# Eight layers on eight cores: weight folds, key and value projections and the last job of TensorE in another order

## The chip, the cores and the metric

One Trainium2 chip, all 8 of its NeuronCores. The cores share nothing: core c computes 128 of the 256 rows of batch c // 2, and all run the same program on their own data. Cores 0 to 3 are one die, 4 to 7 the other. The metric is the device time of one execution in microseconds (us), which is that of the slowest core.

## The reference

Four blocks, each an attention and a feed-forward part, each added to x through a gate tanh(g):

```python
x = x + tanh(g_xattn[0]) * L0_xattn(ctx, layernorm(x))  # top-76 mask of ctx Wq (ctx Wk)^T, sigmoid of it, symmetrised
x = x + tanh(g_ffn[0])   * L0_ffn(layernorm(x))         # 16 experts of width 176, top 6, and a shared one of 352
x = x + tanh(g_xattn[1]) * L1_xattn(layernorm(x), ctx)  # "latent": 16 heads, low-rank queries and keys
x = x + tanh(g_ffn[1])   * L1_ffn(layernorm(x))         # "ternary": weights rounded to -1, 0, 1 by their mean size
x = x + tanh(g_xattn[2]) * L2_xattn(layernorm(x), ctx, ctx)  # "shared": 4 groups of keys for 16 heads
x = x + tanh(g_ffn[2])   * L2_ffn(layernorm(x))         # "lora": dense, and top 2 of 8 adapters
x = x + tanh(g_xattn[3]) * L3_xattn(layernorm(x), ctx)  # "causal"
x = x + tanh(g_ffn[3])   * L3_ffn(layernorm(x))         # "adapter": top 2 of 8
```

x is (4, 256, 256), ctx is (4, 256, 64), all float32. The quantiser of the ternary part takes mean(|w|) over each whole weight matrix before any sign can be known.

## The kernel before

Each engine has one hand-written program, and the engines meet at semaphores. PSUM has 8 banks. `all_fills()` lists every filling of every bank in order; `begin(key)` on TensorE (PE) waits until the bank's previous filling was read (`drained`), `end` marks the bank `filled`, and `wait_filled` / `wait_drained` are the readers' side. Readers are ScalarE (ACT: `evacuate`) and VectorE (DVE). An engine never overtakes within its own program, so the order in which a program is written sets the order of the work; an evacuation that stands in front of an ACT loop holds up everything behind it.

The span falls into these stages:

- **Start and folds (0 to 33 us).** SyncE (SP) issues all loads in one queue: `start`, `tables`, `first`, `wkr1`, four `mix1` and four `wq1`, then seven expert groups (`in_experts`), then, after the PE filled `fold mixed 3`, `w12` (1408 KB) and `w3T`, the ternary weights. DVE runs ten rounds of max and replace on two 128x256 tiles (L699 to L711) to find each row's 76th value; it starts when `first` has landed. PE meanwhile multiplies the latent layer's weights together (`fold_keys` L1019, `fold_mixed` L1040, `fold_mix` L1052, `fold_query` L1062, `fold_gather` L1072); each result is copied out by ACT. The `graph` transposes (L1134) need DVE's mask; DVE then adds them to x (L727), and the norm, `turn("moe")` (L976) and the router (L1145) follow. `keep_busy(n, bank)` (L1080) is n matmuls of ones whose result nobody reads.
- **Experts (33 to 69).** For each of seven groups PE makes two products (`up`, L1155) and one (`down`, L1168). Ahead of the last group stands `weight_means(0)` (L1177), which waits for ACT's two sums of |w12| (`weight_sums`, L502), and these wait for the load of `w12`.
- **Latent attention (69 to 98).** Four items of four heads. Per item: scores, row maximum (DVE L800), exponentials (ACT L543), transposes (`turned`, L1225), row sums (L1261) and values (L1273), output (L1291). Between the scores of items 1 and 2 stand the queries of items 2 and 3 (L1305) and three `fold_out` (L1030).
- **Ternary (98 to 110).** Ahead of its `turn` PE centres two weights (L1009).
- **Shared attention (110 to 135).** As the latent one, with scores at L1246 and maxima at L808. The causal layer's key and value projections, which need only ctx, are put here: `causal_keys(0)` (L1203) ahead of its `turn`, `causal_keys(1)` and `causal_values` (L1211) between the scores of items 1 and 2. ACT copies them out (L522, and L411 into V) behind the exponentials of item 0.
- **Lora, causal attention, adapter (135 to 171).** `job` routes: logits, maximum, exponential, top 2, weighted rows, transposed (`mixed`), last product `y`. In the adapter the transposes of the weighted rows and of the weights go into one bank, and two products (L1413, L1414) end it. DVE adds y (L675), SP stores.

A float32 matmul stands in the profile as two records; `x16` is eight matmuls.

Of the kernel before, what the change touches and what calls it, by code (L numbers as in the profile page):

```python
# [19 lines left out]
ACT = mybir.ActivationFunctionType  # L20
# [31 lines left out]
FIRST_TURN = {"shared": 2, "causal": 4}  # L52
# [3 lines left out]
def attention_fills(phase):  # L56
# [5 lines left out]
    more = []  # L62
    if phase == "latent":
        more = [(6, (phase, "q", 2)), (7, (phase, "q", 3))] + [(4 + n, ("fold", "out", n)) for n in range(1, 4)]
    order = s[0] + s[1] + more + s[2] + t[0] + s[3] + t[1] + v[0] + t[2] + v[1]
# [3 lines left out]
def all_fills():  # L69
# [7 lines left out]
    order += [(4, ("graph", 0)), (0, ("fold", "gather", 3)), (3, ("moe", "turn", 0)), (7, ("moe", "router", 0))]  # L77
# [11 lines left out]
    order += [(0, ("centred", "wq", 0)), (1, ("centred", "ra", 0)), (7, ("ternary", "turn", 0))]  # L89
    order += [(k, ("ternary", "up", k)) for k in range(3)] + [(3, ("ternary", "y", 0))]  # L90
    order += [(0, ("centred", "wb", 0)), (6, ("k3", 0)), (7, ("shared", "turn", 0)), (5, ("k3", 1)), (4, ("v3", 0))]
    order += attention_fills("shared")
    order += [(7, ("lora", "turn", 0)), (6, ("lora", "down", 0)), (3, ("centred", "dr", 0)),
              (5, ("lora", "mixed", 0)), (4, ("lora", "y", 0))]
    order += [(7, ("causal", "turn", 0)), (6, ("causal", "q", 0))] + attention_fills("causal")
    order += [(7, ("adapter", "turn", 0)), (6, ("adapter", "down", 0)), (5, ("adapter", "mixed", 0)),
# [17 lines left out]
def build(nc, a, out):  # L114
    with ExitStack() as ctx:
# [150 lines left out]
        tanh1_ready, exp_ready, weighted = sem("tanh1_ready"), sem("exp_ready"), sem("weighted")  # L266
# [140 lines left out]
        def _(act):  # L407
# [46 lines left out]
            for i in range(2):  # L454
                wait_filled(act, "sim", i)
            act.wait_ge(bank_read, 1)
            for i in range(2):
                last = act.activation(sg[:, i, :], sim[i], ACT.Tanh, scale=0.5 / HD)
            last.then_inc(tanh_edges, 1)
            act.wait_ge(tanh_edges, 2)  # L460
            act.activation(sg, sg, ACT.Copy, bias=1.0).then_inc(edges_ready, 1)
# [9 lines left out]
            mixed_out(0)  # L471
            mixed_out(1)
            mix_out(0)
            folded_out(0)
# [12 lines left out]
            folded_out(3)  # L487
# [1090 lines left out]
```

## Time and profile before

| | us |
|---|---|
| median of 3 runs (lowest, highest) | 173.61 (172.78, 174.58) |
| the profiled execution, whole | 173.33 |
| its span on the slowest core, core 0 | 171.1 |
| spans of cores 1 to 7 | 168.6, 170.9, 168.5, 168.0, 169.4, 167.7, 167.4 |
| mean granted TensorE clock, cores 0 to 7 | 0.962, 0.985, 0.965, 0.980, 0.984, 0.975, 0.982, 0.982 |
| busy share on core 0: PE, DVE, ACT, POOL | 91%, 55%, 38%, 8% |

A span runs from the first to the last instruction of a core; the execution has 2.2 us around the longest of them. Times below are from the span's start. PE's busy share includes the matmuls of ones. A granted clock of 1.00 is 2.4 GHz and one of 0.50 is 1.2 GHz; a value between them is a stretch with both.

### The profile page before, as it was taken

What the parts mean: (1) busy time and instruction counts of PE and PEld (TensorE: products, weight loads), DVE (VectorE), ACT (ScalarE), POOL (GpSimd) and SP (SyncE); (2) the same over time, 40 slices, a digit from 0 to 9 for tenths busy, and PEclk for the clock granted to TensorE, in tenths of its full rate; (3) what the DMA queues carried; (4) which work ended last, traced back from release to release, by engine and by line L of the source; (5) the groups of instructions that cost most, each with busy time, mean ns of one, the idle gap of its engine ahead of it and who ended that gap; (6) DMA issues with size and microseconds to landing.
All of it is one profiled execution on the core that took longest, in us unless ns stands there. A gap on an engine that the chain in (4) does not pass through costs nothing.

```text
span 171.1 us, 3329 instructions; the slowest of 8 cores (167.4 to 171.1 us)
## 1 busy us (share of the span) xinstructions
PE 155.9 (91%) x1282; PEld 123.4 (72%) x1282; DVE 94.8 (55%) x263; ACT 64.5 (38%) x184; POOL 14.3 (8%) x43
## 2 busy tenths in 40 slices
PE   7949898899999999899999989995999999899983
PEld 6727554799999987685767679873788777778671
DVE  0399942254523357855997551344577542788441
ACT  2333574321111074249771021039541022596020
POOL 2420010500000000400000010000000011210010
PEclk9987999999999999999999999999569999999996
DMA  4899999999999998791000000000000000000000
GB/s 110 249 309 318 321 354 336 334 345 330 352 313 337 212 395 293 156 256 49 4 0 0 6 0 0 0 0 4 0 0 4 0 0 0 6 0 4 0 2 31
DMA packets 6383, 23.24 MB, mean 136 GB/s; under 512 B 712, under 2 KB 2464, under 8 KB 5600
## 3 DMA queue, kind: packets, MB, share of 16 engines
q1 hardware_dynamic: 6368, 23.03, 42.6%
q8 instruction: 10, 0.16, 0.4%
q14 instruction: 5, 0.04, 0.1%
HBM read 22.90 MB, written 0.13 MB: 135 GB/s over the span
## 4 chain that ended last, share of the span: by engine, by line
PE 67%; DVE 15%; ACT 6%; issue 5%; DMA 3%; POOL 2%; SPq 1%; DVEq 0%; ACTq 0%; POOLq 0%
PE PS L1155 11%; PE PS L1080 5%; PE PS L1225 5%; PE PS L1168 5%; PE PS L1246 4%; PE PS L1370 3%; DMA first<-in_first 3%; PE PS L1261 3%; PE PS L1062 2%; PE PS L1305 2%; PE PS L1294 2%; PE PS L1279 2%; ACT less L502 2%; DVE arena L750 2%; PE PS L1241 2%
## 5 line engine op out<-in xcount | busy, mean ns | idle before, releaser
L1080 PE MATMUL PS<-ones 128*128 128x128 f32 x134 | 23.0, 306 | 1.1 <-DVE absum L683 1.1
L1155 PE MATMUL PS<-XT,WE 128*128 128x128 f32 x200 | 23.7, 276 | 0.0
L1155 PEld LDWEIGHTS PS<-XT,WE 128*128 128x128 f32 x200 | 23.2, 192 | 0.2
L1080 PEld LDWEIGHTS PS<-ones 128*128 128x128 f32 x134 | 19.3, 209 | 5.0 <-issue 3.7
L543 ACT ACTIVATE WE<-PS,NM,RS 128x256 f32<-128x256 f32 x32 | 17.6, 577 | 5.0 <-DVE NM L802 2.7
L808 DVE TENSOR_REDUCE NM<-PS 128x2 f32<-128x512 f32 x16 | 10.0, 684 | 10.4 <-PE PS L1246 10.4
L1225 PE MATMUL PS<-tables,WE 128*128 128x128 f32 x96 | 14.4, 295 | 1.0 <-ACT WE L543 0.6
L1225 PEld LDWEIGHTS PS<-tables,WE 128*128 128x128 f32 x96 | 11.9, 152 | 2.6 <-ACT WE L543 1.0
L818 DVE COPY WE<-PS 128x512 f32<-128x512 f32 x20 | 13.0, 675 | 1.5 <-PE PS L1225 1.5
L411 ACT ACTIVATE WE<-PS 128x512 f32<-128x512 f32 (+3 forms) x13 | 6.3, 494 | 18.6 <-PE PS L1225 8.8
L1168 PE MATMUL PS<-WE,early 128*128 128x256 f32 x50 | 12.2, 383 | 0.2 <-DVE early L785 0.2
L772 DVE SCALAR_TENSOR_TENSOR gated<-early,PS 128x512 f32<-128x512 f32 (+2 forms) x7 | 4.4, 630 | 13.4 <-ACT early L508 9.7
L508 ACT ACTIVATE early<-PS 128x512 f32<-128x512 f32 (+2 forms) x7 | 3.9, 551 | 21.1 <-PE PS L1155 21.1
L353 POOL TENSOR_TENSOR RS<-MV,eps 128x1 f32<-128x1 f32 x8 | 1.7, 210 | 119.6 <-DVE MV L648 119.6
L1168 PEld LDWEIGHTS PS<-WE,early 128*128 128x128 f32 x50 | 9.0, 190 | 1.7 <-DVE early L785 0.6
L1246 PE MATMUL PS<-arena,WE 32*128 32x256 f32 x64 | 7.6, 429 | 2.1 <-ACT V L411 1.8
L543 ACT ACTIVATE WE<-PS,NM 128x256 f32<-128x256 f32 x16 | 7.4, 486 | 4.1 <-DVE NM L808 4.0
L1246 PEld LDWEIGHTS PS<-arena,WE 32*128 32x128 f32 x64 | 5.0, 201 | 3.9 <-ACT V L411 2.2
L800 DVE TENSOR_REDUCE NM<-PS 128x4 f32<-128x1024 f32 (+1 forms) x5 | 5.0, 1006 | 3.9 <-PE PS L1241 3.9
L411 ACT ACTIVATE XT<-PS 128x256 f32<-128x256 f32 x6 | 2.3, 384 | 12.7 <-PE PS L999 10.3
L543 ACT ACTIVATION_READ_ACCUMULATOR WE<-PS,NM,RS 128x1 f32 x32 | 6.9, 217 | 0.0
L646 DVE BATCH_NORM_STATS2 BN<-first 128x6 f32<-128x256 f32 x8 | 3.4, 428 | 6.1 <-DMA first<-in_first 5.8
(211 smaller groups left out, 263.3 us busy)
## 6 DMA issues: line engine op xcount, KB each, us to landing
WE<-in_experts SPq DMA_DIRECT2D x5, 1536.0 KB, 29.1
arena<-in_out SPq DMA_DIRECT2D x4, 640.0 KB, 19.2
arena<-in_mix SPq DMA_DIRECT2D x4, 576.0 KB, 10.1
arena<-in_wq SPq DMA_DIRECT2D x4, 512.0 KB, 13.0
arena<-in_w SPq DMA_DIRECT2D x1, 1408.0 KB, 30.2
WE<-in_experts SPq DMA_DIRECT2D x1, 1152.0 KB, 17.0
WE<-in_experts SPq DMA_DIRECT2D x1, 768.0 KB, 37.7
arena<-in_w3T SPq DMA_DIRECT2D x1, 640.0 KB, 30.0
```

What stands on the lines that cost most here:

```text
L411: last = act.activation(dst, src(PS[:, bank, :]), ACT.Copy)
L543: last = act.activation(PR[:, n, k * S:(k + 1) * S], PS[:, bank, i * S:(i + 1) * S], ACT.Exp, bias=NM[:, n, k:k + 1], scale=1.0 if phase = ...
L800: link(dve.tensor_reduce(maximum, PS[:, at:at + banks, :].rearrange("p x (i s) -> p (x i) s", i=2), AX, ALU.max, negate=True))
L808: dve.tensor_reduce(NM[:, n, 2 * x:2 * x + 2], PS[:, bank, :].rearrange("p (i s) -> p i s", i=2), AX, ALU.max, negate=True).then_inc(raw_m ...
L818: dve.tensor_copy(by_pair(n, x), pair_in_bank(PS[:, bank, :])).then_inc(drained[bank], 1)
L1080: mm(PS[:, bank, 0:P], ones[:, :], ones[:, :], start=True, stop=True)
L1155: last = mm(PS[:, bank, f * P:(f + 1) * P], w[:, c, f * P:(f + 1) * P], XT[:, c, :], start=c == 0, stop=c == 1)
L1168: last = mm(PS[:, bank, 0:D], H[:, g % 2, f * P:(f + 1) * P], E_d[g][:, f, :], start=c0 + f == 0, stop=c0 + f == CH0 - 1)
L1225: last = pe.transpose(PS[:, bank, (2 * t + i) * P:(2 * t + i + 1) * P], PR[:, n, at:at + P], ident[:, :])
L1246: last = mm(at, (q3 if causal else XTP)[rows, j, :], keys, start=not causal, stop=not causal or i == 1, tile_position=(PAD * a, 0))
L1261: mm(PS[wide * e:wide * (e + 1), bank, at:at + P], DEN[:, n, j:j + 1].to_broadcast([P, wide]), ident[:, :], start=True, stop=True)
L1370: last = mm(PS[:, bank, at:at + P], w12[:, 2 * m + c, (2 * k + f) * P:(2 * k + f + 1) * P], XT[:, c, :], start=c == 0, stop=c == 1)
```

## The change

No work is added to or taken from the computation; of 67 filler matmuls 57 are left, and these parts change place:

- `first` is loaded ahead of `tables`.
- At the start ACT copies the keys out ahead of the two tanh of the graph layer, and puts these between the `mixed` copies. PE has 1 filler in place of 3 ahead of `fold_mixed(0)` and none in place of 2 behind it.
- The graph transposes stand ahead of the last three folds, `turn("moe")` ahead of `fold_gather(3)`, with 3 and 1 fillers in place of 6 and 2.
- Latent: scores of item 2 ahead of the output folds, and waiting only for the queries of item 2. Folds 1 and 2 go to banks 6 and 7 behind those scores, fold 3 to bank 2 behind the scores of item 3. ACT copies folds 1 and 2 behind the exponentials of item 1, fold 3 behind those of item 2.
- `causal_keys(0)` moves ahead of the ternary `turn`, `causal_keys(1)` ahead of the shared one, `causal_values` to the start of the lora job (with 1 filler in place of 3). On ACT the copies move with them; the values are copied behind lora's exponential. The first transposes of the shared layer get 4 fillers in place of 2.
- Adapter: the weights' transpose gets a bank and a wait of its own and goes first, its copy and its product too; DVE's scaling of the rows (L901) moves behind the top-2 step.

```diff
-    order = s[0] + s[1] + more + s[2] + t[0] + s[3] + t[1] + v[0] + t[2] + v[1]
+        queries = [(6, (phase, "q", 2)), (7, (phase, "q", 3))]
+        outputs, last = [(5 + n, ("fold", "out", n)) for n in (1, 2)], [(2, ("fold", "out", 3))]
+    order = s[0] + s[1] + queries + s[2] + outputs + t[0] + s[3] + last + t[1] + v[0] + t[2] + v[1]
...
             sp.dma_start(start[:, :], a["start"]).then_inc(context_loaded, 16)
+            sp.dma_start(first[:, :], a["first"]).then_inc(first_loaded, 16)
             sp.dma_start(tables[:, :], a["tables"]).then_inc(tables_loaded, 16)
-            sp.dma_start(first[:, :], a["first"]).then_inc(first_loaded, 16)
...
             keys_out(0)
             keys_out(1)
-            mixed_out(0)
-            mixed_out(1)
+            act.wait_ge(bank_read, 1)
+            for i in range(2):
+                wait_filled(act, "sim", i)
+                act.activation(sg[:, i, :], sim[i], ACT.Tanh, scale=0.5 / HD).then_inc(tanh_edges, 1)
+                mixed_out(i)
...
                 exponents(phase, 0)
-                if phase == "shared":
-                    causal_keys_out(1)
-                    causal_values_out()
                 if phase == "latent":
                     query_out(2)
                     query_out(3)
-                    output_weights_out(1)
                 exponents(phase, 1)
                 if phase == "latent":
+                    output_weights_out(1)
                     output_weights_out(2)
-                    output_weights_out(3)
                 exponents(phase, 2)
                 if phase == "latent":
+                    output_weights_out(3)
                     turned_out(phase, 1, 1)
...
+                if phase == "lora":
+                    causal_values()
+                    keep_busy(1, FREE)
+                else:
+                    in_wait(phase, 0)
...
                     keep_busy(6, mixed)
+                    pe.wait_ge(chosen_ready, 2)
+                    chosen = begin(phase, "chosen", 0)
+                    end(pe.transpose(PS[0:E3, chosen, 0:P], SC[:, 0:E3], ident[:, :]), phase, "chosen", 0)
+                    begin(phase, "mixed", 0)
                     pe.wait_ge(weighted, 1)
```

PE, end of the folds, before (L1052 is `fold_mix(3)`, the first L1072 `fold_gather(2)`, L1062 `fold_query(3)`, L1134 graph, L976 `turn`, L1145 router):

```order
L1052 MATMUL PS<-tables,hidden 128x128 x2
L1072 MATMUL PS<-tables,less 128x128 x4
L1062 MATMUL PS<-arena,PM 64x256 x4
L1134 MATMUL PS<-tables,early 128x128 x2
L1072 MATMUL PS<-tables,less 128x128 x4
L1080 MATMUL PS<-ones 128x128 x6
L976 MATMUL PS<-tables,XN 128x128 x2
L1080 MATMUL PS<-ones 128x128 x2
L1145 MATMUL PS<-tables,XT 128x16 x2
```

The same place after the change, where each line number is some lines further (L1136 graph, L978 `turn`, L1150 router):

```order
L1136 MATMUL PS<-tables,early 128x128 x2
L1058 MATMUL PS<-tables,hidden 128x128 x2
L1078 MATMUL PS<-tables,less 128x128 x4
L1068 MATMUL PS<-arena,PM 64x256 x4
L1086 MATMUL PS<-ones 128x128 x3
L978 MATMUL PS<-tables,XN 128x128 x2
L1078 MATMUL PS<-tables,less 128x128 x4
L1086 MATMUL PS<-ones 128x128
L1150 MATMUL PS<-tables,XT 128x16 x2
```

Graph has moved ahead of three folds and the `turn` ahead of one, so they no longer stand between DVE's mask and the router.

PE, the latent layer, before (L1305 queries, L1241 scores, L1030 output folds, L1225 transposes of the exponentials):

```order
L1241 MATMUL PS<-KR,WE 128x256 x8
L1305 MATMUL PS<-XT,GQ 128x128 x8
L1030 MATMUL PS<-arena 64x256 x12
L1241 MATMUL PS<-KR,WE 128x256 x4
L1225 MATMUL PS<-tables,WE 128x128 x8
L1241 MATMUL PS<-KR,WE 128x256 x4
L1225 MATMUL PS<-tables,WE 128x128 x8
```

And after (L1246 scores, L1310 queries, L1036 folds, L1230 transposes):

```order
L1246 MATMUL PS<-KR,WE 128x256 x8
L1310 MATMUL PS<-XT,GQ 128x128 x8
L1246 MATMUL PS<-KR,WE 128x256 x4
L1036 MATMUL PS<-arena 64x256 x8
L1230 MATMUL PS<-tables,WE 128x128 x8
L1246 MATMUL PS<-KR,WE 128x256 x4
L1036 MATMUL PS<-arena 64x256 x4
L1230 MATMUL PS<-tables,WE 128x128 x8
```

The scores of item 2 now stand directly behind the queries, two folds ahead of the transposes of item 0, and the third fold ahead of those of item 1.

PE, start of the shared layer, before (L1203 and L1211 are the causal projections, L1423 the turn, L1246 the scores):

```order
L1203 MATMUL PS<-start,wk 128x256 x2
L1423 MATMUL PS<-tables,arena 128x128 x4
L1080 MATMUL PS<-ones 128x128 x2
L1246 MATMUL PS<-arena,WE 128x256 x8
L1203 MATMUL PS<-start,wk 128x256 x2
L1211 MATMUL PS<-wv,start 128x256 x2
L1246 MATMUL PS<-arena,WE 128x256 x4
L1080 MATMUL PS<-ones 128x128 x2
```

And after (L1208 keys, L1429 turn, L1251 scores):

```order
L1208 MATMUL PS<-start,wk 128x256 x2
L1429 MATMUL PS<-tables,arena 128x128 x4
L1086 MATMUL PS<-ones 128x128 x2
L1251 MATMUL PS<-arena,WE 128x256 x12
L1086 MATMUL PS<-ones 128x128 x4
```

The scores of three items now follow one another, as in the causal layer, and no projection stands between them.

## Rows read from the trace of the kernel before

**Rows 1.** The page's first line: the span of the slowest core.

```profile
span 171.1 us, 3329 instructions; the slowest of 8 cores (167.4 to 171.1 us)
```

**Rows 2.** Timeline, core 0: start us, length us, engine, line, tiles [idle before <-releaser].

```profile
11.10 1.74 PE L1019 MATMUL PS<-kvT,arena 64*64 64x256 f32 x16 [2.68 <-ACT kvT L411]
...
28.98 0.48 DVE L727 SCALAR_TENSOR_TENSOR first<-PS,CA,first 128x256 f32<-128x256 f32 x1 [5.35 <-PE PS L1134]
...
32.60 0.59 PE L1145 MATMUL PS<-tables,XT 128*128 128x16 f32 x4
```

**Rows 3.** The `w12` load (L316) on core 7: its issue, and us to landing.

```profile
L316 SPq DMA_DIRECT2D arena<-in_w x1: 606/606/606, 23.6 to 23.6; - x1
...
DMA to landing us min/median/max: 34.3/34.3/34.3
```

**Rows 4.** Timeline, core 7, last expert groups.

```profile
57.90 1.48 ACT L502 ACTIVATE less<-arena 128x1536 f32<-128x1536 f32 x1
...
61.13 0.30 PEld L1177 LDWEIGHTS PS<-absum,ones 128*128 128x128 f32 x2 [0.85 <-ACT less L502]
```

**Rows 5.** Timeline, core 0, last expert groups.

```profile
63.26 0.38 PE L1177 MATMUL PS<-absum,ones 128*128 128x2 f32 x2 [0.24 <-ACT less L502]
```

**Rows 6.** Timeline, core 0, latent attention.

```profile
77.17 3.00 PE L1030 MATMUL PS<-arena 128*64 128x256 f32 x24
...
77.70 0.66 ACT L411 ACTIVATE WE<-PS 128x256 f32<-128x256 f32 x2
...
80.11 1.13 PE L1241 MATMUL PS<-KR,WE 64*128 64x256 f32 x8
...
81.41 1.23 DVE L800 TENSOR_REDUCE NM<-PS 128x4 f32<-128x1024 f32 x1 [2.04 <-PE PS L1241]
...
81.63 1.14 PE L1225 MATMUL PS<-tables,WE 128*128 128x128 f32 x8 [0.39 <-ACT PM L411]
...
83.77 1.09 PE L1225 MATMUL PS<-tables,WE 128*128 128x128 f32 x8
...
87.54 0.66 PE L1261 MATMUL PS<-tables,DEN 128*64 128x128 f32 x8 [0.20 <-DVE DEN L814]
```

**Rows 7.** A group of the page: xcount | busy us, mean ns | idle, releaser.

```profile
L543 ACT ACTIVATE WE<-PS,NM,RS 128x256 f32<-128x256 f32 x32 | 17.6, 577 | 5.0 <-DVE NM L802 2.7
```

**Rows 8.** Timeline, core 0: the ternary turn, and causal keys.

```profile
100.36 0.44 PE L976 MATMUL PS<-tables,XN 128*128 128x128 f32 x2
...
111.16 1.13 PE L1203 MATMUL PS<-start,wk 64*128 64x256 f32 x4
```

**Rows 9.** Timeline, core 0: the additions around shared attention, and its scores.

```profile
109.55 0.48 DVE L675 SCALAR_TENSOR_TENSOR first<-PS,CA,first 128x256 f32<-128x256 f32 x1 [1.76 <-PE PS L1378]
...
113.57 1.26 PE L1246 MATMUL PS<-arena,WE 32*128 32x256 f32 x16 [0.24 <-ACT WE L411]
...
118.55 1.13 PE L1246 MATMUL PS<-arena,WE 32*128 32x256 f32 x8 [1.80 <-ACT V L411]
...
135.39 0.48 DVE L675 SCALAR_TENSOR_TENSOR first<-PS,TG,first 128x256 f32<-128x256 f32 x1 [0.86 <-PE PS L1294]
```

**Rows 10.** A stretch, core 0: busy us by engine, PEclk, DMA share, GB/s.

```profile
122.00:126.00 4.00, 4.00 (x18) 3.17 (x18) 2.40 (x5) 1.57 (x7) 0.00 (x0) 0.50 0.00 0
```

**Rows 11.** Timeline, core 6, DVE: additions that begin and end the shared stage.

```profile
109.32 0.48 DVE L675 SCALAR_TENSOR_TENSOR first<-PS,CA,first 128x256 f32<-128x256 f32 x1 [1.76 <-PE PS L1378]
...
131.97 0.48 DVE L675 SCALAR_TENSOR_TENSOR first<-PS,TG,first 128x256 f32<-128x256 f32 x1 [0.86 <-PE PS L1294]
```

**Rows 12.** Timeline, core 0, causal attention: first scores, last addition.

```profile
145.31 2.00 PE L1246 MATMUL PS<-arena,WE 32*128 32x256 f32 x24
...
161.72 0.48 DVE L675 SCALAR_TENSOR_TENSOR first<-PS,TG,first 128x256 f32<-128x256 f32 x1 [0.86 <-PE PS L1294]
```

**Rows 13.** Timeline, core 0, end of the adapter job.

```profile
167.64 0.69 PE L1414 MATMUL PS<-WE,early 8*128 8x256 f32 x2
168.46 0.48 DVE L675 SCALAR_TENSOR_TENSOR first<-PS,GR,first 128x256 f32<-128x256 f32 x1 [2.18 <-PE PS L1414]
```

More of the change, by code:

```diff
@@ L50 @@
 PAD = 32
-FIRST_TURN = {"shared": 2, "causal": 4}
+FIRST_TURN = {"shared": 4, "causal": 4}
 LAYER = {"latent": 0, "shared": 1, "causal": 2}
@@ L61, in attention_fills @@
     v = [[(6 + n % 2, (phase, "v", n))] for n in range(ITEMS)]
-    more = []
+    queries, outputs, last = [], [], []
     if phase == "latent":
-        more = [(6, (phase, "q", 2)), (7, (phase, "q", 3))] + [(4 + n, ("fold", "out", n)) for n in range(1, 4)]
-    order = s[0] + s[1] + more + s[2] + t[0] + s[3] + t[1] + v[0] + t[2] + v[1]
+        queries = [(6, (phase, "q", 2)), (7, (phase, "q", 3))]
+        outputs, last = [(5 + n, ("fold", "out", n)) for n in (1, 2)], [(2, ("fold", "out", 3))]
+    order = s[0] + s[1] + queries + s[2] + outputs + t[0] + s[3] + last + t[1] + v[0] + t[2] + v[1]
     return order + [(3, (phase, "y", 0))] + t[3] + v[2] + v[3]
@@ L76, in all_fills @@
     order += [(bank, ("fold", name[:-1], int(name[-1]))) for bank, name in folds]
-    order += [(4, ("graph", 0)), (0, ("fold", "gather", 3)), (3, ("moe", "turn", 0)), (7, ("moe", "router", 0))]
+    order += [(5, ("graph", 0)), (0, ("fold", "gather", 3)), (3, ("moe", "turn", 0)), (7, ("moe", "router", 0))]
     for g in range(NG):
@@ L88, in all_fills @@
     order += attention_fills("latent")
[L89 removed]
+    order += [(0, ("centred", "wq", 0)), (1, ("centred", "ra", 0)), (2, ("k3", 0)), (7, ("ternary", "turn", 0))]
     order += [(k, ("ternary", "up", k)) for k in range(3)] + [(3, ("ternary", "y", 0))]
[L91 removed]
+    order += [(0, ("centred", "wb", 0)), (6, ("k3", 1)), (7, ("shared", "turn", 0))]
     order += attention_fills("shared")
[L93 removed]
+    order += [(0, ("v3", 0)), (7, ("lora", "turn", 0)), (6, ("lora", "down", 0)), (3, ("centred", "dr", 0)),
               (5, ("lora", "mixed", 0)), (4, ("lora", "y", 0))]
     order += [(7, ("causal", "turn", 0)), (6, ("causal", "q", 0))] + attention_fills("causal")
[L96 removed]
+    order += [(7, ("adapter", "turn", 0)), (6, ("adapter", "down", 0)), (3, ("adapter", "chosen", 0)),
+              (5, ("adapter", "mixed", 0)),
               (4, ("adapter", "y", 0))]
@@ L453, in _ @@
             gate_factors()
[L454 to L461, printed above, removed]
             def mixed_out(n):
@@ L596, in _ @@
             turn_out("ternary")
+            causal_keys_out(0)
             for k in range(3):
@@ L899, in job @@
                     dve.tensor_tensor(GR[:, :], TG[:, 6:7], RS[:, :], ALU.mult)
-                else:
-                    dve.scalar_tensor_tensor(LR[:, 0:n], rows, RS[:, :], bdr_3[:, 0:n], ALU.mult, ALU.add) \
-                        .then_inc(drained[bank], 1)
                 dve.wait_ge(v_step, steps[0])
@@ L1315, in attention @@
                 scores(phase, 1)
-                if phase == "shared":
-                    causal_keys(1)
-                    causal_values()
                 if phase == "latent":
@@ L1360, in _ @@
             centred("ra", ra_2)
+            causal_keys(0)
             turn("ternary")
```

71 lines of the change are left out of this document (39 added, 32 removed).

## The prediction

> **What bounds the kernel now.** I read the page first, then the chain of waits, then the timeline stage by stage. No engine bounds the whole span of 171.1 us [rows 1]. The program is one dependent chain, and PE carries most of it. So I look in each stage for what PE or the next addition to x waits for last.
>
> At the start, PE's first key fold waits 2.68 us for ACT's copy of kvT, which stands behind the two tanh. DVE has its mask early and then waits 5.35 us for PE's graph transposes, because eight folds stand ahead of them; the router follows at 32.60 [rows 2]. In the experts, the weight means run at 63.26 on core 0 [rows 5]. Core 7 reaches that place sooner and meets another limit: the load of `w12`, issued at 23.6, takes 34.3 us and lands at 57.9 [rows 3]. ACT starts its sums at 57.90, and PE has waited 0.85 us when it comes to the means at 61.13 [rows 4]. So from landing to means are 3.23 us.
>
> In the latent layer DVE waits 2.04 us for the third item's scores, which stand behind three folds [rows 6]. In the shared layer PE waits 1.80 us for ACT's copy of V ahead of the third item's scores, and later runs at a granted clock of 0.50, which is 1.2 GHz [rows 9, 10].
>
> **The start.** Graph moves ahead of three folds: four transposes, four 64-row matmuls of 256 columns and two transposes. Eight recorded transposes take 1.09 us and a fold of the 64-row kind 1.00 (3.00 / 3) [rows 6], so 1.1 + 1.0 + 0.5 = 2.6 us go from ahead of DVE's addition. Of the 2.68 us wait I expect about 1 us gone: the copy no longer stands behind the tanh, but `tables`, from which kvT is made, now lands after `first`. Four fillers go ahead of and behind `fold_mixed(0)`, 0.27 us each at most (1.09 / 4): 0.9 us. The router would come about 4.5 us sooner on core 0.
>
> That can't all arrive. The means can't run before `w12` has landed and ACT has summed it. SP will issue `w12` sooner, since it waits for `fold mixed 3`, but it goes into a queue that is full of expert weights, so I take its landing as unchanged. By core 7's landing the means stand at 57.9 + 3.23 = 61.13, by core 0's own path at 63.26 - 4.5 = 58.8. The metric is that of the slowest core, so I take the later: **-2.1 us** (bounds -2.1 and -4.5). PE will then stand idle for about 61.1 - 58.8 = 2.3 us ahead of the means.
>
> **Latent.** The new order costs something. The queries' copies of items 2 and 3 end together at 78.36, so that of item 2 at about 78.05; PE has finished the queries at 77.2 and now waits 0.85 us, which the folds had covered. Scores 78.1 to 79.1, folds 1 and 2 to 81.1. ACT: four exponentials of 0.55 (17.6 / 32 [rows 7]) from 78.36 to 80.56, then the copies of folds 1 and 2, about 0.6 each, to 81.7. The transposes of item 0 need banks 6 and 7, so the copies: they end at 82.3, where now they end at 82.7 (81.63 + 1.1) [rows 6]. Scores of item 3 to 83.3, fold 3 to 84.3, its copy to 84.9, and only then can the transposes of item 1 write to its bank 2. They start at 83.77 now [rows 6], so they are 1.15 us late. About 0.45 of this is absorbed, as PE later waits for DVE's reciprocal (0.20 at 87.54 [rows 6]) and output product. DVE's third maximum comes 2.0 us sooner, but what waits for it, item 2's transposes, stands behind item 1's. **+0.7 us**; bounds -1.6 (the 2.04 us gained, less the turn below) and +1.5.
>
> Row and rule meet here: PE already waits 0.39 us at 81.63 for ACT's copy of a fold out of the bank that it needs [rows 6]. By the Trainium skill, Perfetto Trace Analysis, section "Matmuls", independent matmul groups should rotate through the banks so that the evacuation of one overlaps the next group. By that rule each fold in its new place, directly ahead of a group that takes its bank, exposes its copy; the trace's 0.39 us agrees.
>
> **Ternary.** `causal_keys(0)` takes 1.13 us, its last 0.25 overlapped [rows 8]. PE has only an estimated 0.35 us of idle time between the centred weights and the turn at 100.36 [rows 8]. **+0.55 us** (0 to 0.9). ACT's copy of it falls into ACT's idle time ahead of the first ternary tanh.
>
> **Shared.** From the first scores to the closing addition are 135.39 - 113.57 = 21.82 us [rows 9]. The causal layer does the same work with three items' scores together, in 161.72 - 145.31 = 16.41 us, and with POOL's step on the maxima and two mask matmuls besides [rows 12]. The new order is that of the causal layer. Bounds: 16.41 from above, 15.0 from below with those extras taken off in full. I take 15.6, nearer the lower, as the extras stand on the path: **-6.2 us**. Of this, what the low clock costs can be seen apart: the stage takes 135.39 - 109.55 = 25.84 us on core 0 [rows 9] and 131.97 - 109.32 = 22.65 on core 6 [rows 11], so 3.2. The other 3.0 are the 1.80 us wait and the projections in the path.
>
> **Lora.** Two matmuls of values like those of keys (1.13 us [rows 8]) and one filler take the place of three fillers, 1.13 + 0.27 - 0.8 = 0.6 us late at the turn, most of it hidden by the norm on DVE and POOL. ACT's copy of V falls into its wait for the centred weights. **+0.1 us**; without that cover +0.7.
>
> **Adapter.** The last addition now waits for two products, one after the other [rows 13]. The first now needs only the weights' transpose and runs while ACT copies the rows: 0.65 of L1414's 0.69 us, and 0.25 as ACT makes one copy instead of two after the last transpose. **-0.9 us** (-0.5 to -1.2).
>
> **The sum.** 171.1 - 2.1 + 0.7 + 0.55 - 6.2 + 0.1 - 0.9 = 163.25; with the 2.2 us around the span, 165.45. The profiled execution took 173.33 and the median is 173.61, so I add nothing: **165.5 us**.
>
> **Rivals.**
> 1. *The low clock moves into the experts.* On core 0, waits of 2.68 and 1.80 us are each followed by a stretch at a lower clock; the second is in [rows 9, 10]. The new wait of some 2.3 us may be followed by one too. It would lie over the last `up` and `down`, which DVE's signs partly cover: +1.2 us, 166.7. Against it: the work around it is dense. The Trainium skill, TensorE: Matmul & The Clock Gate, section "HAM oscillation", tells of a kernel that waits for loads between bursts of matmuls and starts every burst at half rate; by that rule this rival holds. The shared layer here agrees with it on core 0.
> 2. *The low clock stays in the shared layer* though the 1.80 us wait is gone, as 32-row matmuls and waits for exponentials remain: +1.6 to +3.2, 167.1 to 168.7. Against it: the causal layer has the same order and ran in 16.41.
> 3. *Latent gains.* If fold 3's copy is hidden after all, DVE's 2.04 us count, and the loads land like core 0's need: 165.5 - 2.3 - 1 = 162.2 at best.
> 4. *The load decides less or the early steps do nothing*: -2.1 falls away, 167.6.
> 5. *Not faster.* One mechanism: PE stays at 1.2 GHz over long parts, because the fillers that were taken out had held the clock. A stretch like the shared layer's costs 3.2 us; 8.1 us of gain are gone with 2.5 more such stretches, in latent, shared and causal together: 173.5. From then on it is slower. Only 10 of 67 fillers go, and none inside the attention layers, so little speaks for it.
>
> **How the numbers follow.** Forecast with its range 164.2 to 166.9, rival 1 inside it: 0.55. Rival 3, 162.2 to 164.2: 0.18. Rivals 2 and 4, 166.9 to 169: 0.17. Between 169 and 171.9: 0.03. Within 1% (what this measurement can tell from no change): 0.03. Rival 5: 0.04. The range 163.0 to 168.6 leaves out the best third of rival 3 and all beyond 168.6. Faster by over 1%: 0.55 + 0.18 + 0.17 + 0.03 = 0.93.
>
> **What would show it.** The router near 28 on core 0; L1177 waiting for ACT on all cores, 2 us or more, with ACT's first sum starting at the landing of `w12`; the first latent transposes of item 1 waiting for ACT's copy of PM, and the latent stage 0.7 us longer; the turn ahead of ternary 0.55 us later after its stage's start; no wait ahead of the third scores in the shared layer, 15.6 us from scores to addition, clock 1.00; the last addition 0.9 us nearer to the adapter's turn. The forecast is wrong if `w12` lands more than 1 us off 57.9 on the slowest core, or if the clock falls behind the new wait.

## The result and the profile after

| | before | changed |
|---|---|---|
| median, us (lowest, highest), 4 runs each | 174.04 (172.78, 174.58) | 167.48 (166.30, 168.85) |
| the profiled execution | 173.33 | 166.93 |
| its slowest core | core 0, 171.1 | core 2, 164.8 |
| fastest core | 167.4 | 161.9 |

The ratio is 0.961, with a 95% interval from 0.9516 to 0.9705; it leaves out the longest changed run (168.85), which fell into a slower state that some executions of any kernel on all eight cores show. The prediction was 165.5 us with a range from 163.0 to 168.6, so the time lies inside the range, but of the 8.1 us of gain that it forecast the medians show 6.6. The sum is best checked against the profiled execution: it gave a span of 163.25 us, and the slowest core took 164.8.

The page's first line, and its chain of waits by line, of the changed kernel:

```profile
span 164.8 us, 3290 instructions; the slowest of 8 cores (161.9 to 164.8 us)
...
PE 50%; DMA 28%; DVE 9%; issue 4%; ACT 4%; SPq 2%; POOL 1%; DVEq 0%; POOLq 0%
DMA arena<-in_w 21%; DMA arena<-in_mix 7%; PE PS L1230 7%; PE PS L1086 4%; PE PS L1375 3%; PE PS L1251 3%; PE PS L1266 3%; PE PS L1299 2%; PE PS L1284 2%; PE PS L1160 2%; PE PS L1246 2%; PE PS L1036 2%; PE PS L1173 2%; ACT WE L543 2%; PE PS L1278 2%
```

Before the change the DMA share of this chain was 3%. Now 21% of the span is one load, `w12`. The pieces of the chain on core 2 between 23 and 66 us, in order of time (start us, us, what):

```profile
23.23 34.11 DMA arena<-in_w
...
58.97 1.58 ACT less L502 x2
...
60.59 0.38 PE PS L1182 x2
60.98 3.32 PE PS L1160 x16
```

The load lands at 57.34, ACT sums, and PE's weight means (L1182) start at 60.59: 3.25 us behind the landing, as in [rows 3, 4]. Timeline of core 2, DVE, the seven additions to x that end the stages:

```profile
67.21 0.48 DVE L675 SCALAR_TENSOR_TENSOR first<-PS,TG,first 128x256 f32<-128x256 f32 x1 [1.93 <-PE PS L1173]
97.33 0.48 DVE L675 SCALAR_TENSOR_TENSOR first<-PS,TG,first 128x256 f32<-128x256 f32 x1 [1.29 <-PE PS L1296]
109.97 0.48 DVE L675 SCALAR_TENSOR_TENSOR first<-PS,CA,first 128x256 f32<-128x256 f32 x1 [1.76 <-PE PS L1383]
129.37 0.48 DVE L675 SCALAR_TENSOR_TENSOR first<-PS,TG,first 128x256 f32<-128x256 f32 x1 [0.86 <-PE PS L1299]
135.61 0.48 DVE L675 SCALAR_TENSOR_TENSOR first<-PS,GR,first 128x256 f32<-128x256 f32 x1 [1.62 <-PE PS L1421]
156.26 0.48 DVE L675 SCALAR_TENSOR_TENSOR first<-PS,TG,first 128x256 f32<-128x256 f32 x1 [0.86 <-PE PS L1299]
162.07 0.48 DVE L675 SCALAR_TENSOR_TENSOR first<-PS,GR,first 128x256 f32<-128x256 f32 x1 [1.55 <-PE PS L1421]
```

The distances between such marks give the whole account, slowest core against slowest core:

| stage | before, core 0 | changed, core 2 | difference | forecast |
|---|---|---|---|---|
| start of the weight means | 63.3 | 60.6 | -2.7 | -2.1 |
| means to the experts' addition | 5.5 | 6.6 | +1.15 | 0 |
| latent | 29.0 | 30.1 | +1.1 | +0.7 |
| ternary | 11.8 | 12.6 | +0.9 | +0.55 |
| shared | 25.8 | 19.4 | -6.4 | -6.2 |
| lora | 5.7 | 6.2 | +0.55 | +0.1 |
| causal | 20.65 | 20.65 | 0 | 0 |
| adapter | 6.7 | 5.8 | -0.9 | -0.9 |

The second row is new. On core 0 of the changed kernel the same distance is 5.5 us. The difference is the clock: it appears on cores 2 and 5, the only two with a stretch at 0.50 there, and on no other. A stretch of core 2 (from:to, us, busy us by engine with counts, PEclk, DMA share, GB/s):

```profile
57.00:61.20 4.20, 2.14 (x13) 1.61 (x12) 1.38 (x3) 3.15 (x4) 0.00 (x0) 1.00 1.01 263
61.20:64.60 3.40, 3.40 (x17) 3.30 (x17) 2.67 (x7) 1.85 (x3) 0.00 (x0) 0.50 1.03 412
```

In the first stretch PE is busy for 2.14 of 4.20 us, since it waits for ACT and the load. In the second, behind that wait, the granted clock is 0.50 (1.2 GHz). Core 5 shows the same from 59.7 to 63.1. The means of these two cores and of core 7, timeline, one line per core (cores 2, 5, 7):

```profile
60.59 0.38 PE L1182 MATMUL PS<-absum,ones 128*128 128x2 f32 x2 [2.06 <-ACT less L502]
...
59.67 0.59 PE L1182 MATMUL PS<-absum,ones 128*128 128x2 f32 x2 [2.12 <-ACT less L502]
...
59.28 0.38 PE L1182 MATMUL PS<-absum,ones 128*128 128x2 f32 x2 [0.24 <-ACT less L502]
```

The wait is between 1.1 and 2.1 us on seven cores; two of them lost the clock behind it.

The latent layer, core 0 (timeline), beside [rows 6]:

```profile
74.91 1.13 PE L1246 MATMUL PS<-KR,WE 64*128 64x256 f32 x8 [0.89 <-ACT WE L414]
...
75.97 1.95 PE L1036 MATMUL PS<-arena 128*64 128x256 f32 x16
...
80.27 1.08 PE L1036 MATMUL PS<-arena 128*64 128x256 f32 x8
...
81.40 0.60 ACT L414 ACTIVATE PM<-PS 128x512 f32<-128x512 f32 x1 [0.65 <-PE PS L1036]
...
82.05 1.09 PE L1230 MATMUL PS<-tables,WE 128*128 128x128 f32 x8 [0.70 <-ACT PM L414]
```

The scores of item 2 wait 0.89 us for the queries' copy. Item 1's transposes wait 0.70 us for ACT's copy of fold 3 out of their bank; they start 16.55 us behind the experts' addition, where it was 83.77 - 68.7 = 15.1 us before [rows 6].

### The profile page after: what moved, and what is told of

The parts are those of the page before. It is cut to its first block, busy times and chain, and to the rows that moved or that the text cites. A ratio compares the mean times of both kernels' runs of the same rounds, so it can differ in the third digit from the quotient of the medians.

```text
span 164.8 us, 3290 instructions; the slowest of 8 cores (161.9 to 164.8 us)
## 1 busy us (share of the span) xinstructions
PE 151.0 (92%) x1262; PEld 119.9 (73%) x1262; DVE 94.8 (58%) x263; ACT 64.5 (39%) x184; POOL 14.1 (9%) x43
## 4 chain that ended last, share of the span: by engine, by line
PE 50%; DMA 28%; DVE 9%; issue 4%; ACT 4%; SPq 2%; POOL 1%; DVEq 0%; POOLq 0%
DMA arena<-in_w 21%; DMA arena<-in_mix 7%; PE PS L1230 7%; PE PS L1086 4%; PE PS L1375 3%; PE PS L1251 3%; PE PS L1266 3%; PE PS L1299 2%; PE PS L1284 2%; PE PS L1160 2%; PE PS L1246 2%; PE PS L1036 2%; PE PS L1173 2%; ACT WE L543 2%; PE PS L1278 2%
## 5 line engine op out<-in xcount | busy, mean ns | idle before, releaser
L1160 PE MATMUL PS<-XT,WE 128*128 128x128 f32 x200 | 25.1, 286 | 0.5 <-DMA WE<-in_experts 0.4
L1160 PEld LDWEIGHTS PS<-XT,WE 128*128 128x128 f32 x200 | 24.5, 201 | 1.0 <-DMA WE<-in_experts 0.6
L1086 PE MATMUL PS<-ones 128*128 128x128 f32 x114 | 19.7, 303 | 1.1 <-DVE absum L683 1.1
L1086 PEld LDWEIGHTS PS<-ones 128*128 128x128 f32 x114 | 16.2, 205 | 4.8 <-issue 3.6
L1230 PE MATMUL PS<-tables,WE 128*128 128x128 f32 x96 | 13.4, 277 | 1.4 <-ACT PM L414 0.7
L1230 PEld LDWEIGHTS PS<-tables,WE 128*128 128x128 f32 x96 | 10.6, 141 | 3.7 <-ACT PM L414 1.9
L1173 PE MATMUL PS<-WE,early 128*128 128x256 f32 x50 | 12.1, 387 | 0.0
L824 DVE COPY less<-PS 128x128 f32<-128x128 f32 (+1 forms) x12 | 4.0, 332 | 4.9 <-PE PS L1284 2.9
L708 DVE MAX8 g<-early 128x8 f32<-128x256 f32 x18 | 6.7, 413 | 0.0
L1251 PE MATMUL PS<-arena,WE 32*128 32x256 f32 x64 | 6.3, 393 | 0.3 <-ACT WE L414 0.2
```

The costliest lines, as they stand in the source:

```text
L708: in_turn(dve.max(g8[:, i, :], work[:, i, :]))
L1086: mm(PS[:, bank, 0:P], ones[:, :], ones[:, :], start=True, stop=True)
L1160: last = mm(PS[:, bank, f * P:(f + 1) * P], w[:, c, f * P:(f + 1) * P], XT[:, c, :], start=c == 0, stop=c == 1)
L1173: last = mm(PS[:, bank, 0:D], H[:, g % 2, f * P:(f + 1) * P], E_d[g][:, f, :], start=c0 + f == 0, stop=c0 + f == CH0 - 1)
L1230: last = pe.transpose(PS[:, bank, (2 * t + i) * P:(2 * t + i + 1) * P], PR[:, n, at:at + P], ident[:, :])
L1251: last = mm(at, (q3 if causal else XTP)[rows, j, :], keys, start=not causal, stop=not causal or i == 1, tile_position=(PAD * a, 0))
```

## The experiments

Twelve kernels ran in four groups, each beside the kernel before on the same chip; the ratios are to that. Stage times are those of the profiled execution, from the same marks as in the table.

**1. The latent layer undone.**

```diff
                     latent_queries(3)
-                    wait_drained(pe, phase, "q", 2)
-                scores(phase, 2)
-                if phase == "latent":
-                    fold_out(1)
-                    fold_out(2)
+                    fold_out(1)
+                    fold_out(2)
+                    fold_out(3)
+                    wait_drained(pe, phase, "q", 3)
+                scores(phase, 2)
                 turned(phase, 0)
```

> The changed kernel with its latent layer as it was before (scores of item 2 behind the three output folds, fold 3 in its old bank and place). My theory: the new order exposes ACT's copies of the folds, and the stage from the experts' addition to the latent addition grew from 29.1 to 30.1 us by it. So here the stage takes 29.1 again, item 1's transposes start 15.1 us behind the experts' addition in place of 16.55, and the whole is 1.0 us faster than the changed kernel: ratio to before 0.955. Rival, the third maximum coming sooner on DVE is worth something: the stage stays at 30 or grows, ratio 0.961 or more.

Measured: 166.65 us, ratio 0.958 (0.952 to 0.965). The latent stage is 29.0 us on all eight cores, as the theory has it. The whole kernel doesn't show it: 0.958 against 0.961 is inside the noise, and in the profiled execution `w12` landed later on some cores (59.5 us on core 2, from the first line below). Core 2, then core 6 (timeline):

```profile
59.47 1.48 ACT L501 ACTIVATE less<-arena 128x1536 f32<-128x1536 f32 x1 [3.14 <-DMA arena<-in_w]
...
62.70 0.59 PE L1181 MATMUL PS<-absum,ones 128*128 128x2 f32 x2 [3.49 <-ACT less L501]
...
60.99 0.59 PE L1181 MATMUL PS<-absum,ones 128*128 128x2 f32 x2 [2.80 <-ACT less L501]
```

Cores 1, 2 and 6 waited 3.3, 3.5 and 2.8 us and showed the clock of 0.50 behind the wait, core 1 for 6.8 us, which took it 7.7 us from the means to the addition in place of 5.5. The five others waited 0.5 to 2.3 us and kept 1.00. So the mechanism of rival 1 is seen a second time, and the wait varies by 3 us from core to core.

**2. `w12` loaded ahead of the seventh expert group.**

```diff
-            for g in range(NG):
+            for g in range(NG - 1):
                 experts(g)
             wait_filled(sp, "fold", "mixed", 3)
...
             sp.dma_start(w12[:, :, 0:H1], a["w12"]).then_inc(mlp_loaded, 16)
+            experts(NG - 1)
```

> The changed kernel with the load of w12 issued ahead of that of the seventh expert group. Theory, the landing of w12 is the bound of the experts' end: it lands some 2 us sooner (54.8), PE waits 0.3 us or less ahead of the weight means in place of 1.4 to 2.1, no core shows a granted clock of 0.50 near 60 us, and the slowest core ends 1.5 to 2.5 us sooner: ratio to before 0.95. Rival: the seventh group, which now lands last (57), makes PE wait as long at its first product, and nothing is won (0.961).

Measured: 165.01 us, ratio 0.951 (0.945 to 0.958). On core 0 `w12` lands at 55.0 and the seventh group at 57.9. The means, core 0 (timeline):

```profile
58.59 0.38 PE L1183 MATMUL PS<-absum,ones 128*128 128x2 f32 x2 [0.24 <-ACT less L503]
```

The wait is 0.24 or 0.25 us on every core, the means start between 58.6 and 59.5, no core shows 0.50 before its last microseconds, and the spans lie within 161.6 and 162.5 where they were 161.9 to 164.8. The load was the bound of this place. The rival fell: the seventh group made nobody wait, as PE reaches its first product only then.

**3. The wait filled in place of shortened.**

```diff
                 if g == NG - 1:
+                    keep_busy(8, 5)
                     weight_means(0, 0, 2)
```

> The changed kernel with 8 matmuls of ones (1.1 us) ahead of the weight means, where PE waits for ACT's sums of w12. Theory, the wait lets the clock fall (core 2: 0.50 from 61.2 to 64.6 us, 1.2 us lost): with the wait filled no core shows 0.50 there, core 2's stretch from the means to the addition is 5.4 us and not 6.6, and the slowest core ends 1.2 us sooner; cores whose wait is under 1.1 us lose up to 0.9. Ratio 0.955. Rival, the fall does not hang on the wait: stretches at 0.50 stay, 0.961 or a little more.

Measured: 168.21 us, ratio 0.967 (0.961 to 0.974). In the profiled execution the clock did what the theory says: no core shows 0.50 near 60 us, and from the means to the addition are 5.4 to 5.5 us on all. That is one execution. In the other three 2, 0 and 2 cores have a mean clock under 0.99, and in each execution of the changed kernel 1 or 2, so how often the filler saves the clock is not shown. The price was wrong. I took eight matmuls of ones for 1.1 us; three of them take 0.83 in the trace's rows (x6), so eight take 2.2. On four cores PE reached the means with no wait left, four still waited 0.44 to 0.77 us, and the means start at 60.2 to 61.8 where they were at 58.9 to 60.6. The median is 0.7 us above that of the changed kernel, though the two intervals overlap. A filler costs nothing only up to the length of the wait, and here the wait differs from core to core.

**4. Two bank numbers in the kernel before.**

```diff
-    order += [..., (7, ("shared", "turn", 0)), (5, ("k3", 1)), (4, ("v3", 0))]
+    order += [..., (7, ("shared", "turn", 0)), (6, ("k3", 1)), (7, ("v3", 0))]
```

> The kernel before, in which only the banks of the second causal keys and the causal values are 6 and 7 in place of 5 and 4, so that the third item's scores in the shared layer do not wait for ACT's copy of V. The two projections stay between the scores of items 1 and 2. Theory: the 1.80 us wait goes or shrinks under 0.5, and with it the stretch at 0.50 behind it, so the shared stage takes 22.5 us or less on all cores (25.9 on core 0 before): the slowest core ends 3 us sooner, ratio 0.98. Rival, the low clock comes from the narrow matmuls of the layer: the stretch at 0.50 stays, 24 us, ratio 0.99.

Measured: 168.07 us, ratio 0.968 (0.962 to 0.974), more than expected. Core 0, scores of item 2, first transposes, and the additions around the shared layer:

```profile
107.49 0.48 DVE L675 SCALAR_TENSOR_TENSOR first<-PS,CA,first 128x256 f32<-128x256 f32 x1 [1.75 <-PE PS L1378]
...
114.62 1.13 PE L1246 MATMUL PS<-arena,WE 32*128 32x256 f32 x8
...
115.94 0.71 PE L1080 MATMUL PS<-ones 128*128 128x128 f32 x4 [0.19 <-ACT arena L522]
...
128.53 0.48 DVE L675 SCALAR_TENSOR_TENSOR first<-PS,TG,first 128x256 f32<-128x256 f32 x1 [0.86 <-PE PS L1294]
```

The scores no longer wait, PE stops three times in the stage, for about 0.2 us each, the stage takes 21.0 us on all eight cores, and none shows 0.50 in it. That splits the shared layer's 6.4 us: 25.84 on core 0 before, 22.65 on core 6, which had the same wait of 1.80 us and kept its clock [rows 11], 21.04 without the wait as well, 19.4 with the projections away. The wait on core 6 before (timeline):

```profile
118.32 1.13 PE L1246 MATMUL PS<-arena,WE 32*128 32x256 f32 x8 [1.80 <-ACT V L411]
```

So 3.2 is the clock, 1.6 the wait, 1.6 the projections. Slowest core against slowest core the span fell by 5.5 us, from 171.1 to 165.6: 4.8 of it (25.84 to 21.04) is the shared layer, where I had expected 3, and 0.7 the start, with the means at 62.53 on core 4 where core 0's were at 63.26 [rows 5]. The other executions agree on the clock: in the four of this kernel 0, 0, 2 and 1 cores have a mean clock under 0.99, in each of the kernel before that ran beside them 6 to 8.

**5. Both mends together** (experiments 1 and 2). The edits are the two above.

> Both mends together: the changed kernel with w12 loaded ahead of the seventh expert group and with the latent layer as before. Theory, the two add: no wait over 0.3 us at the weight means, latent stage 29.0 us, slowest core at about 161.5, ratio to before 0.945. Rival, the latent layer's gain is already in the other (no more than noise): 0.951.

Measured: 163.39 us, ratio 0.941 (0.938 to 0.945); six runs within 163.30 and 163.61. The two add.

**6. The projections where PE waits for ACT's copy of a turn.**

```diff
             turn("ternary")
+            pe.wait_ge(kv3_loaded, 32)
+            causal_key(0)
...
             end(last, "shared", "turn", 0)
-            keep_busy(2, 4)
+            causal_key(1)
...
                 if phase == "lora":
-                    causal_values()
-                    keep_busy(1, FREE)
+                    causal_value(0)
...
                 end(last, phase, "turn", 0)
-                in_wait(phase, 3)
+                if phase == "lora":
+                    causal_value(1)
```

> As base2, and the causal projections only where PE waits for ACT's copy of a turn: one matmul of values ahead of lora's turn and one behind it (no fillers there), the first matmul of causal_keys(0) behind the ternary turn, the second behind the shared turn in place of 2 fillers. Theory: lora's turn starts 0.6 us sooner behind the addition (0.55 in place of 1.2) and the stage takes 5.7 in place of 6.2, the ternary stage 11.9 in place of 12.65: 1.2 us less, ratio 0.938. Rival: with fillers taken out the clock falls somewhere in 110 to 135 us, or the second key matmul delays the shared scores by as much: no gain, 0.945.

Measured: 161.94 us, ratio 0.935 (0.930 to 0.940). Stages: ternary 11.84, shared 19.4, lora 5.7. Core 0, the start of lora:

```profile
123.31 0.70 PE L1217 MATMUL PS<-wv,start 64*128 64x256 f32 x2
124.03 0.44 PE L1004 MATMUL PS<-tables,first 128*128 128x128 f32 x2
124.39 0.70 PE L1217 MATMUL PS<-wv,start 64*128 64x256 f32 x2
125.02 0.67 PE L1401 MATMUL PS<-WE,XT 128*128 128x72 f32 x4
```

One matmul of values lies ahead of the turn, one behind it, and both are now free: lora takes 5.7 us as before the change.

**7. The projections back between the scores, in free banks.** The order of before in ternary, shared and lora, on top of experiment 5, with `(6, ("k3", 1)), (7, ("v3", 0))` as in experiment 4.

> As base2, but all causal projections back where they were before the change, the second keys and the values between the scores of items 1 and 2 of the shared layer, in banks 6 and 7 that no scores wait for. Theory: shared stage 21.0 us in place of 19.4, ternary 11.8 in place of 12.65, lora 5.7 in place of 6.2, so the sum is the same within 0.3 us as base2, and what the change gained in the shared layer was the wait for the bank with its low clock, not the place of the work. Rival, work taken out of the attention layer is worth its 1.6 us and what it costs elsewhere is partly hidden: base2 is 1 us or more faster than this.

Measured: 163.77 us, ratio 0.943 (0.938 to 0.947), against 0.941 of experiment 5. Stages: shared 21.04, ternary 11.78, lora 5.68, which is 0.2 us more than the sum of the other kernel's 19.4, 12.64 and 6.24. The theory stands: the place that the change gave the projections won 1.6 us and lost 1.4; what it gained in the shared layer was the wait and the clock behind it.

**8. The old start.** Orders and fillers of the first 33 us as before, on top of experiment 5; the core of it:

```diff
             fold_query(2)
+            fold_mix(3)
+            fold_gather(2)
+            fold_query(3)
             for i in range(2):
                 wait_drained(pe, "sim", i)
...
-            fold_mix(3)
-            fold_gather(2)
-            fold_query(3)
-            keep_busy(3, 4)
-            turn("moe")
             fold_gather(3)
-            keep_busy(1, 4)
+            keep_busy(6, 5)
+            turn("moe")
+            keep_busy(2, 5)
```

> As base2, but with the start of before (order of first and tables, of the tanh, of the graph transposes, and the fillers). Theory: with w12 landing at 55 the path through folds and router sets the means, so the whole 4.5 us of the start counts on a core that had the low clock at the start and 3 on one that had not: means at 62 to 63 in place of 58.6 to 59.5, 3 to 4 us slower than base2, ratio 0.965; a stretch at 0.50 between 11 and 16 us on some cores, behind the wait for kvT. Rival, the landing of w12 holds both (means differ by 1 us or less): 0.95.

Measured: 167.42 us, ratio 0.9635 (0.958 to 0.969). The router starts at 29.9 to 31.2 on seven cores and at 32.7 on core 4, which alone shows 0.50, from 12.1 for 3.4 us. In experiment 5 it starts at 26.9 to 27.9. So the new start is worth 3 to 3.3 us, another 1.5 to 2 on a core that lost the clock, and with `w12` out of the way all of it reaches the end: 4 us in the median.

**9. Fold 3 behind the values of item 0**, on top of experiment 6 and the latent order of the change.

```diff
                 turned(phase, 1)
                 inverse_rows(phase, 0)
                 values(phase, 0)
+                if phase == "latent":
+                    fold_out(3)
```

> As split, with the latent order of the change (scores of item 2 ahead of the folds, folds 1 and 2 behind them in banks 6 and 7), but fold 3 behind the values of item 0, still in bank 2, so that no transposes of exponentials wait for its copy. Theory, the change's order loses by ACT's copies in front of a group that needs their bank: without fold 3's, item 1's transposes start 0.7 us sooner and the latent stage takes 29.1 to 29.4 us in place of the 30.1 of the changed kernel; against split, which has the old order (29.0), that is 0.1 to 0.4 us slower, ratio 0.936. Rival, the 1.0 us came from the queries' copies (0.9 us wait ahead of scores of item 2) or from something else: 30 us again, ratio 0.941.

Measured: 164.00 us, ratio 0.947 (0.943 to 0.950): slower than experiment 6, and a longer latent stage than either order had: 31.2 us. Item 1's transposes do start sooner, 14.8 us behind the addition, but the fold then found a wait of its own (core 0, timeline):

```profile
78.06 1.09 PE L1241 MATMUL PS<-tables,WE 128*128 128x128 f32 x8
...
79.74 0.61 DVE L751 TENSOR_SCALAR arena<-arena,thr 128x768 f32<-128x768 f32 x1
80.39 1.02 DVE L752 SCALAR_TENSOR_TENSOR arena<-arena,thr 128x768 f32<-128x768 f32 x1
...
81.54 0.66 DVE L820 COPY WE<-PS 128x512 f32<-128x512 f32 x1
...
82.35 1.08 PE L1040 MATMUL PS<-arena 128*64 128x256 f32 x8 [1.74 <-DVE WE L820]
```

DVE works on the signs of a ternary weight ahead of its copy of item 1's transposes, and the fold needs that bank. I had not looked at DVE's queue.

**10. Fold 3 behind the values of item 1**, against experiment 9.

```diff
-                if phase == "latent":
-                    fold_out(3)
                 turned(phase, 2)
                 inverse_rows(phase, 1)
                 values(phase, 1)
+                if phase == "latent":
+                    fold_out(3)
...
                 exponents(phase, 3)
+                if phase == "latent":
+                    output_weights_out(3)
```

> As late_fold, whose third fold (in bank 2 behind the values of item 0) waited 1.74 us for DVE's copy of item 1's transposes out of that bank: here it stands behind the values of item 1, and ACT copies it behind the exponentials of item 3. Now neither its bank nor its copy is waited for. Theory, the cost of the change's latent order is the exposed copies and waits of folds, and nothing else in it is worth more than 0.3 us: latent stage 28.9 to 29.3 us against 29.0 for the old order, ratio 0.936. Rival, the 0.9 us wait for the queries' copy, which the folds no longer cover, stays as a loss: 29.8 or more, ratio 0.940. A third: DVE's third maximum, 2 us sooner, is worth something at last, and the stage falls under 28.7.

Measured: 162.63 us, ratio 0.938 (0.934 to 0.942). The latent stage takes 29.45 us, between the theory and its first rival. PE's waits in it, core 1:

```profile
PE PS L1258 <- ACT WE L416: 0.9, 1, 0.9
PE PS L981 <- DVE XN L673: 0.4, 1, 0.4
PE PS L1308 <- DVE WE L829: 0.4, 1, 0.4
```

No bank wait is left but that for the queries' copy. So of the 1.1 us, 0.7 (30.12 to 29.45) came from fold 3's place, and 0.4 stays against the old order's 29.03. The 0.9 us wait that the folds had covered is the likely rest; no run takes it away alone. DVE's third maximum comes 2 us sooner (73.86 - 63.15 = 10.7 us behind the addition, 81.41 - 68.7 = 12.7 in [rows 6]) and brought nothing. By the stage, the order of before stays the best that was tried.

**11. More fillers ahead of the transposes that make kvT**, on top of experiment 6.

```diff
-            keep_busy(2, 6)
+            keep_busy(5, 6)
             pe.wait_ge(kv_ready, 1)
```

> As split, with 5 matmuls of ones in place of 2 ahead of the transposes that make kvT, where PE waits for POOL and so for the landing of tables. Theory: in split one core of eight waited 1.76 us there and then ran at 0.50 from 8.7 to 15.5 us, which cost it some 1.5 to 2 us up to the router (29.7 against 27.0); with 2.4 us less idle time no core shows 0.50 before 17 us, the slowest core ends 0.5 to 1 us sooner in the median: ratio 0.931. Rival, the three matmuls (0.83 us) delay the keys on cores where tables lands early: routers 0.3 to 0.8 us later, ratio 0.936 or more.

Measured: 161.96 us, ratio 0.936 (0.932 to 0.940), no difference from experiment 6. One core of eight still lost the clock, core 2 from 14.7, and behind another wait (timeline):

```profile
13.04 0.66 PE L1048 MATMUL PS<-arena 128*64 128x128 f32 x8 [1.13 <-DMA arena<-in_mix]
...
14.96 1.98 PE L1070 MATMUL PS<-arena,PM 128*64 128x256 f32 x8 [0.52 <-issue]
```

Whether the fillers removed the other stretch can't be told from one execution of each; it stays open.

**12. The adapter's end on PE and ACT as before**, DVE's order kept, on top of experiment 6.

```diff
-                    pe.wait_ge(chosen_ready, 2)
-                    chosen = begin(phase, "chosen", 0)
-                    end(pe.transpose(PS[0:E3, chosen, 0:P], SC[:, 0:E3], ident[:, :]), phase, "chosen", 0)
...
+                    last = pe.transpose(PS[0:E3, mixed, P:2 * P], SC[:, 0:E3], ident[:, :])
...
+                    mm(PS[:, bank, 0:D], HWT, wu_3, start=True, stop=False)
+                    last = mm(PS[:, bank, 0:D], WT, bu_3[0:E3, :], start=False, stop=True)
```

> As split, with the adapter's end as before: both transposes in one bank, one evacuation of two copies, the product with the rows first and that with the weights last, 2 fillers between. DVE's order stays that of the change. Theory: the last addition comes 0.8 to 1.0 us later behind that of the causal layer (6.8 in place of 5.85), ratio 0.940. Rival, a part of the gain was DVE's order: 0.3 to 0.6 only.

Measured: 161.92 us, ratio 0.936 (0.931 to 0.942). The adapter stage is 6.51 us on all cores, against 5.81 in experiment 6 and 6.74 before. So 0.7 us of the gain is PE's and ACT's order and 0.2 is DVE's: less than the theory's 0.8 to 1.0, and more than the 0.3 to 0.6 of the rival, which was right that DVE's order had a part. The median doesn't show the 0.7 us, but the fastest core of each execution does: 158.9 to 159.2 us here, 158.2 to 158.6 in experiment 6. The time is the slowest core's, and what its start drew covers so small a difference.

## Where the forecast held and where it missed, step by step

The time fell inside the range, but the forecast had named two signs of being wrong, and one of them came: the clock fell behind the new wait.

- **The load as the bound of the start: right, and the most useful step.** The load landed where it did before, within its spread: 57.34 on core 2, 0.6 us ahead of the 57.9 I took. PE's idle time there was forecast as 2.3 us and is 2.1. Experiment 2 shows the bound by moving it.
- **The start itself: the total right, its parts not.** The router on core 0 moved from 32.60 to 28.1, the 4.5 us that I had added up. But core 0 had lost 1.5 to 2 us to a low clock between 11 and 15 us before, which I had seen and not priced; the reordering alone is worth 3 to 3.3 (experiment 8). One term was mis-sized, too. I took 1.09 us, the time of eight transposes, for four, as if a transpose stood in the profile as two records like a float32 matmul; it stands as one (four transposes, then four matmuls, core 0 before, timeline):

```profile
26.86 0.63 PE L1072 MATMUL PS<-tables,less 128*128 128x128 f32 x4 [0.42 <-ACT less L411]
27.42 1.08 PE L1062 MATMUL PS<-arena,PM 128*64 128x256 f32 x8
```

So the three folds take about 2.0 us and not 2.6. The unpriced clock and the mis-sized term met: that the total came out is luck.

- **Rival 1 came true where I had forecast that it would not.** The failed step reads "Against it: the work around it is dense". The wait of 2.1 us was followed by 1.2 GHz on two cores, at the price that I gave, 1.2 us; with it the forecast was 166.7, and the profiled execution took 166.93. That it is so close is partly luck, as the other misses, +1.15 and -0.85, nearly cancel. The metric is the slowest of eight cores, so two cores of eight are enough. I had called the shared layer a case for this rival on core 0; it is one on seven cores, and core 6 waited the same 1.80 us and kept its clock. The Trainium skill, TensorE: Matmul & The Clock Gate, section "HAM oscillation", tells of a kernel whose bursts of matmuls start slow behind each wait for a load. Its waits are longer than these, and the trace agrees only in part: cores 2 and 5 lost the clock behind 2.06 and 2.12 us, cores 1 and 4 kept it behind 2.03 and 2.04.
- **Rival 2 and rival 5: no.** Without the wait no core shows 0.50 in the shared layer, with ten fillers fewer. **Rival 4: no**, the means start 2.7 us sooner. **Rival 3: no**; in experiment 10 the maximum comes 2 us sooner, no wait of fold 3's is left, and the stage is still not shorter than before.
- **Latent: mechanism right, +1.1 in place of +0.7.** Item 1's transposes were forecast 1.15 us late and are 1.5; 0.4 us was absorbed, as forecast.
- **Ternary: +0.9 in place of +0.55.** `causal_keys(0)` is nearly uncovered. The turn waits for XN, which is ready at 98.14 on core 0, and PE starts the keys at 98.01; my 0.35 us of idle time was not there.
- **Shared: -6.4 for -6.2, and its split held**: 3.2 for the clock, 1.6 where I had 1.80 for the wait, 1.6 for the projections. The 15.6 us from scores to addition was an estimate between two bounds, and it came within 0.25 us.
- **Lora: wrong by its cover, +0.55 for +0.1.** The step was "most of it hidden by the norm". The norm's factor was ready at about 137.6 before and PE's product at 137.5, so the cover was 0.1 us, and the 0.6 us late turn went straight to the end. I should have read the two times, not the name of the releaser.
- **Adapter: -0.9 for -0.9**, with 0.2 of it from DVE's order, which I had not named.

Summed on the slowest core, the misses are +1.15 (clock), +0.4, +0.3 and +0.45 (latent, ternary, lora), -0.55 for the landing and -0.3 for shared and adapter: +1.45 of the 1.55 us between 163.25 and 164.8. The last 0.1 lies behind the last addition (2.64 us before, 2.73 now).

## What to carry to other kernels

Before moving work away from a wait, see whether the wait is for a bank: two bank numbers took 5.5 us off this kernel, and moving the work itself added nothing until each piece was cut to fit a gap where the engine waits anyway. When a stage is shortened ahead of a fixed load, follow the load too: it becomes a wait, its length differs from core to core, the clock may fall behind it, and one core is enough to lose the gain. Cover is the difference of two times, and an engine that releases last by 0.1 us covers 0.1 us.

The fastest kernel here, experiment 6, takes 0.935 of the time before (161.94 us), where the change alone has 0.961; experiments 11 and 12 can't be told from it.

## What the runs showed of the hardware

- The same load in the same program landed at 55.6 to 57.9 us on the eight cores before, the last on core 7 [rows 3], and in experiment 1 the wait for it differed by 3.0 us between cores. The order in which two loads are issued in a full queue moved their landings: `w12` from 56.8 to 55.0 us on core 0 and by 0.4 to 2.4 us on the eight cores, the seventh expert group from 52.9 to 57.9 on core 0 (one execution of each kernel).
- The low clock cost 1.15 us in the experts on core 2, 2.2 on core 1 of experiment 1, where it lasted twice as long, and 1.6 or 3.2 us in the shared layer before. The stretches at 0.50 that were looked at stand behind a wait of PE: for ACT's copy of kvT (2.41 to 2.68 us before the change, cores 0, 2 and 6), for ACT's copy of V (1.80 us), for ACT's sums of `w12` (2.06 to 3.49), for the tile of POOL from which kvT is made (1.76 us in experiment 6, core 7), for a `mix` load (1.13). Waits of the same kind and length were not followed by one on other cores: 1.80 us before the change on core 6, 2.03 and 2.04 in the changed kernel on cores 1 and 4, 2.33 in experiment 1. What decides between them these runs don't show.
- Cores differ at the start, too. In the changed kernel the matmuls that make kvT (L1112) stand in the profile with a median of 421 ns on core 7 and 273 on core 0, and core 7's router starts last, at 28.6 us. Why it was slower there no run shows.
- A 128x128 float32 transpose stands in the profile as one record and a float32 matmul as two: four transposes took 0.56 us and four 64-row matmuls of 256 columns 1.0.
